# Reordered prologue, waits per gelu piece and later bank release in a two-layer cross-attention kernel

## The chip, the cores and the metric

One Trainium2 chip, one core. The metric is the device time of one execution in microseconds. TensorE is the matmul engine (PE in the profile), VectorE is DVE, ScalarE is ACT, GpSimd is POOL, SyncE is SP. SP and ScalarE issue the transfers of this kernel, each on its own queue.

## The reference

Two cross-attention layers run one after the other on a batch of 4, with 256 query rows, 512 context rows and 256 columns, all float32. Layer 0 has 32 query heads of 8 columns on 8 key heads; layer 1 has 16 heads of 16 and an MLP.

```python
def layer0(x, ctx, mask):                      # 32 heads, 8 key heads
    q, k, v = x @ Wq + bq, ctx @ Wk + bk, ctx @ Wv + bv
    a = softmax(q k^T / sqrt(8) + mask)
    y = (a v) @ Wo + bo + x
    return (y - mean(y)) * rsqrt(var(y) + 1e-6) * gamma + beta

def layer1(x, ctx, keymask):                   # 16 heads
    n = ln(x) * ln1_w + ln1_b
    q, k, v = n @ q_w + q_b, ctx @ k_w + k_b, ctx @ v_w + v_b
    a = softmax(where(keymask, q k^T / sqrt(16), -max))
    h = (a v) @ cproj_w + cproj_b + x
    y = gelu((ln(h) * ln2_w + ln2_b) @ fc_w + fc_b) @ proj_w + proj_b
    return h + y
```

The masks of the inputs hide nothing, but the kernel must handle any mask: it looks at the first mask's largest magnitude at run time and branches on it.

## The kernel before

The work is cut into 24 units of 8 heads each: 16 of layer 0 (four for each batch), then 8 of layer 1 (two for each batch). A unit has 4 steps and a step has 4 slots, so there are 384 slots of scores. In each slot TensorE makes one product of queries and keys (`scores`, L1197, tile sc) of which VectorE takes the row maxima (`maxima`, L922). Eight steps later (LAG, that is LB = 32 slots) it makes the same scores turned around with the maximum subtracted (`shifted`, L1217 in layer 0 and L1223 in layer 1, tile st), ScalarE takes the exponential (`exp`, L1055), and once a step TensorE multiplies by the values (`values`, L1249 and L1252, tile outp). The first 32 slots have only scores, the last 32 only the rest.

The row maxima reach the shifted scores by a way of their own: GpSimd splits them into three bfloat16 parts, TensorE transposes them (piece "m", L1328), ScalarE copies the result (`take_maxima`, L1101), and SP writes it as three more rows of the queries (`max_rows`, L702 and L707).

Everything else is called a dense piece and goes through two shared PSUM banks, `misc[0]` and `misc[1]`: keys and queries (k0, q0, k1_0, k1_1, q1), values (v0 to v3), the turned attention output (o), its transposes (a0, a1) and projections (w0, w1), the normed rows (y1, y2), the MLP's first products (f0 to f3, each a pair of pieces of the inner dimension) and second (p0, p1, one for each half of the rows), the transposed maxima (m), and two that look at masks (flag, all). A planner written in Python, `schedule`, gives each piece a slot and a bank ahead of time. It keeps `bank_free` for each bank, the slot from which it counts as read, set in `finish`; "m" and "o" are its small pieces and go ahead of the others. The choice between the two banks is this:

```python
def next_bank(busy):
    if busy is not None:
        return 1 - bank_of[busy]
    return last_bank if bank_free[last_bank] < bank_free[1 - last_bank] else 1 - last_bank
```

The plan only orders the instructions. On the chip TensorE waits (`take`) until the bank that it writes has been read by its reader, and since TensorE's queue is in order, all that stands behind waits too. After slot 418 (`over`) the planner puts one piece of work in each slot and no longer looks at whether a bank is free, only at which.

The gelu is Gelu_apprx_tanh on ScalarE for batches 2 and 3; for batches 0 and 1 ScalarE and VectorE share it by a tanh (`TANHS`), so that the table need not change.

The prologue: SP loads the context and the transposed input of batch 0, ScalarE's queue loads the weights, the columns of constants (col, and colk with the keys' bias in both halves) and the identity (ident). TensorE runs COLD = 9 warm-up products of ones, then k0, q0, v0 to v3 and flag of batch 0, then WARM = 31 warm-ups. ScalarE waits for `s_const` (POOL's scaled biases) before it reads anything. Keys and queries are split into bfloat16 parts (`split`), written to DRAM (`write_pairs`, L622 and L626) and read back in the layout of the scores (`read0`, L674). In the first 32 slots, every third slot without a dense piece gets FILL = 4 warm-ups.

Of the kernel before, what the change touches and what calls it, by code (L numbers as in the profile page):

```python
# [86 lines left out]
L1_SLOT = L1_FIRST * UNIT_SLOTS  # L87
PV_AT = 1
BURST_AT, BURST = 3, 2
COLD, WARM = 9, 31  # L90
ABS_AT, FLAG_AT = 24, 46
SPACING = 6
EV_AT = 2
# [38 lines left out]
def schedule():  # L132
# [58 lines left out]

    def finish(op, k):
        used[op] = k + 1 + (done == k)
        bank_free[bank_of[op]] = used[op] + (1 if op[0] in ("f0", "f1", "f2", "f3") else 2) + (FULL_AT + 1 if op[0][:2] in ("k0", "q0", "k1", "q1") else 2 if op[0] in ("o", "c0") else 0)

    k, cut, done = 0, -SPACING, None
    while small or large or now:
        row = pieces.setdefault(k, [])
        while small and small[0][0] <= k and (over or bank_free[next_bank(now and now[0])] <= k + 1):
            _, n, b = small.pop(0)  # L200
            start((n, b), now and now[0])
            row.append((n, b, 0))
            finish((n, b), k)
        over = k > LAST_PV
        if k < LB:
            credit = GROUP if k % GROUP == GROUP - 1 else 0
        elif k < L1_SLOT + LB:
            credit = BURST if k % BANKS == BURST_AT else 0
        else:
            credit = 1 if over else 0 if k % BANKS == PV_AT else 2  # L210
        while credit > 0:
            if now is None:
                can = [(due(*op), i, op) for i, op in enumerate(large) if ready(*op) is not None and ready(*op) <= k
                       and (op[0][:2] not in ("k0", "q0", "k1", "q1") or k >= cut + SPACING)]
                if not can or bank_free[next_bank(None)] > k and not over:
                    break
                op = min(can)[2]
                large.remove(op)
                start(op, None)
                now = [op, 0]  # L220
            op, a = now
            row.append((*op, a))
            now[1] += 1
            credit -= 0 if over else 1
            if now[1] == parts_of(op[0]):
                finish(op, k)
                done = k
                if op[0][:2] in ("k0", "q0", "k1", "q1"):
                    cut = k
                now = None  # L230
                if over:
                    break
        k += 1
# [100 lines left out]
def build(nc, xT, x, ctxT, mask, keymask, keymaskT, Wq0, Wk0, Wv, Wo0, Wq1, Wk1, Wc1, fcw, pjw, cols, rows, eye, out):  # L334
    with ExitStack() as ctx:
# [120 lines left out]
            h, t = divmod(c // HALVES, QT) if layer == 0 else divmod(c, QT)  # L456
            return half, h, t

        W_COUNT = (4, 1, 1, 3, 1, 2, 1, 1)
        s_w = [sem(f"weights_in{i}") for i in range(len(W_COUNT))]  # L460
        s_mask = sem("first_mask_in")
        s_mask2 = sem("other_masks_in")
# [186 lines left out]
        def _(sp):  # L649
# [3 lines left out]
            def load_xT(b):  # L653
                sp.dma_start(xTs[:], xT[b:b + 1].rearrange("o (c p) q -> p (o c) q", p=P)).then_inc(s_xT, 16)
# [72 lines left out]

            load_ctx(0)
            load_xT(0)
            sp.wait_ge(s_w[6], 16 * W_COUNT[6])  # L730
            sp.wait_ge(s_w[7], 16 * W_COUNT[7])
            mask_rows = mask.rearrange("b (t p) k -> p (b t) k", p=P)
# [58 lines left out]
        def _(pool):  # L791
# [8 lines left out]
            for l, n in enumerate(("bq0", "bq1")):  # L800
                k = COL[n][0]
                last = pool.tensor_scalar(colq[:, l, :], col[:, k:k + C], SCALE[l], None, ALU.mult)
            k = COL["fcb"][0]
            pool.tensor_scalar(fcbh[:], col[:, k:k + FT], 0.5, None, ALU.mult).then_inc(s_const, 1)

            def masks():

# [44 lines left out]
            for i, (at, _, _) in enumerate(SPLITS):  # L852
                if at == -1 and i >= FIRST:
                    split(pool, chain, i)
            biases()
            pool.tensor_copy(identb[:], ident[:]).then_inc(s_eye, 1)
            masks()
            clamp(0)
# [172 lines left out]
        def _(act):  # L1031
            def load(i, tile, src):
# [1 line left out]

            act.dma_start(wk0[:, 0:C * KF[0]].rearrange("p (c n) -> p c n", c=C),
                          Wk0.rearrange("(c p) n -> p c n", p=P)).then_inc(s_w[6], 16)
            load(7, wq0, Wq0.rearrange("(c p) n -> p c n", p=P))
            for h in range(HALVES):
                load(0, colk[h * HALF:(h + 1) * HALF], cols[0:HALF])
            load(0, col, cols)  # L1040
            load(0, ident, eye)
            load(1, wv, Wv.rearrange("(c p) n -> p c n", p=P))
            act.dma_start(kmcol8[:], keymaskT).then_inc(s_km, 16)
            act.dma_start(kmrow8[:], keymask).then_inc(s_km, 16)
# [130 lines left out]
        def _(pe):  # L1175
# [106 lines left out]
            def dense(n, b, a):  # L1282
# [25 lines left out]
                    o = int(n[-1])  # L1308
                    ins = keys(m, lambda c: wk1[:, c, o * P:(o + 1) * P], b, a)
                elif n == "flag":  # L1310
                    pe.wait_ge(s_w[0], 16 * W_COUNT[0])
                    pe.wait_ge(s_fl, 1)
                    ins = pe.transpose(m[0:1, 0:P], mabs[:, 0:1], ident[:])
                elif n == "all":
# [14 lines left out]
                elif n == "o":  # L1329
                    pe.wait_ge(s_oe, b + 1)  # L1330
                    for i in range(2 * QT):
                        ins = pe.transpose(m[:, i * P:(i + 1) * P], oT[:, b % 2, i * P:(i + 1) * P], ident[:])  # L1332
                elif n in ("a0", "a1"):
                    layer = int(n[1])
                    first = b * NU[layer] + layer * L1_FIRST
                    for k in range(NU[layer]):
                        emptied(pe, first + k, "o")
                    ins = turn(m, att)
                elif n in ("w0", "w1"):
                    if a == 0:  # L1340
                        emptied(pe, b, "a" + n[1])
                    of = u[:, 0, :].rearrange("p (c q) -> p c q", c=C) if (n, b) == ("w1", B - 1) else fT
                    ins = to_model(m, wo0 if n == "w0" else wc1, a, of)
                elif n in ("y1", "y2"):
                    pe.wait_ge(s_z, ZS[n, b] + 1)
                    ins = turn(m, z)
                elif n == "q1":
                    if a == 0:
                        if b == 0:
                            pe.wait_ge(s_w[4], 16 * W_COUNT[4])  # L1350
                        emptied(pe, b, "y1")
                    ins = queries(m, wq1, fT, a)
                elif n[0] == "f":
                    if a == 0:
                        if b == 0:
                            pe.wait_ge(s_w[5], 16 * W_COUNT[5])
                        emptied(pe, b, "y2")
                    k, c = divmod(a, C)
                    o = 2 * int(n[1]) + k
                    ins = pe.matmul(m[:, k * LQ:(k + 1) * LQ], wfc[:, c, o * P:(o + 1) * P], fT[:, c, :],  # L1360
                                    start=c == 0, stop=c == C - 1)
                else:
                    t = int(n[1])
                    if a == 0:
                        await_(pe, s_g, max((gelus(f, c) for f, c in TANHS if c == b), default=0))
                        emptied(pe, b, *(f for f in FC if (f, b) not in TANHS))
                    ins = pe.matmul(m[:, 0:D], g[:, a, t * P:(t + 1) * P], wpj[:, a, :], start=a == 0, stop=a == FT - 1)  # L1367
                if a == parts_of(n) - 1:
                    filled(ins, n, b)
# [5 lines left out]
            def attention(add_mask, first, last):  # L1375
                for k in range(first, last):
# [12 lines left out]
                        values(t - LAG - 1)  # L1389
                    for n, b, a in PIECES.get(k, ()):  # L1390
                        dense(n, b, a)
                    if k < LB and k % GROUP == GROUP - 1 and not PIECES.get(k):
                        for _ in range(FILL):
                            warm()

# [2 lines left out]
                warm()  # L1398
            for n, b, a in PIECES[-1]:
                dense(n, b, a)  # L1400
            for i in range(WARM):
                warm()
            emptied(pe, 0, "flag")
            first_masked = pe.value_load(flag[0:1, 0:1].bitcast(I32))
# [52 lines left out]
```

## Time and profile before

| | |
|---|---|
| Median of 3 runs | 461.2 us |
| All runs | 457.45, 462.22, 461.2 us |
| Profiled execution | 461.0 us, span 459.2 us |
| TensorE busy | 428.1 us (93%) |
| VectorE busy | 310.6 us (68%) |
| ScalarE busy | 300.3 us (65%) |
| Mean granted clock of TensorE | 0.981 |
| First score, first shifted score | 22.11 us, 44.39 us |

### The profile page before, as it was taken

To read this page: it belongs to the slowest core of one execution; us is meant where nothing else is said; L and a number is where in the kernel's file an instruction comes from. 1 tells how busy PE (TensorE), PEld (TensorE's weight loads), DVE (VectorE), ACT (ScalarE), POOL (GpSimd) and SP (SyncE) were. 2 spreads that over 40 slices of the span, in tenths; PEclk is the share of its full clock that TensorE was granted. 3 is DMA by queue.
4 is the path that set the end of the run, shared out by engine and by line. 5 is a ranking of instruction groups with operands and counts; after the bars stand their busy time and mean duration, and the time that the engine had idled before them with its cause. 6 is when DMAs were issued, how large, how long until landed. Compare 5 with 4: busy or idle time off the path is not lost.

```text
span 459.2 us, 7521 instructions
## 1 busy us (share of the span) xinstructions
PE 428.1 (93%) x2701; PEld 195.1 (42%) x2702; DVE 310.6 (68%) x584; ACT 300.3 (65%) x589; POOL 128.5 (28%) x216
## 2 busy tenths in 40 slices
PE   8998999999989999999999999999989999799896
PEld 3444332333223223223233234454555666466685
DVE  5297778777987778788578867787769675531210
ACT  3126777777678876777576776778678558866230
POOL 6333651431443240641234313242201010010100
PEclk9998999999999999799799999999999999999999
DMA  6795594223311135352113327532503000000000
GB/s 192 193 325 170 148 214 154 62 71 59 71 35 28 44 73 127 107 156 92 35 36 104 99 70 200 170 120 105 161 6 107 14 14 2 2 13 13 0 23 27
DMA packets 37675, 41.81 MB, mean 91 GB/s; under 512 B 4384, under 2 KB 32548, under 8 KB 36548
## 3 DMA queue, kind: packets, MB, share of 16 engines
q1 hardware_dynamic: 35276, 39.95, 31.4%
q10 hardware_dynamic: 2360, 1.34, 1.1%
q8 instruction: 24, 0.39, 0.4%
q14 instruction: 15, 0.12, 0.1%
HBM read 25.39 MB, written 15.60 MB: 89 GB/s over the span
## 4 chain that ended last, share of the span: by engine, by line
PE 75%; DVE 9%; ACT 8%; issue 4%; DMA 1%; ACTq 1%; POOL 0%; POOLq 0%; SPq 0%; DVEq 0%
PE sc L1197 14%; PE outp L1249 11%; PE outp L1252 6%; PE st L1217 6%; PE misc L1367 5%; PE st L1223 5%; PE misc L1360 5%; DVE mx L922 5%; ACT pt L1055 4%; PE misc L1280 4%; PE misc L1303 3%; PE misc L1273 3%; PE misc L1267 3%; PE misc L1332 3%; PE misc L1261 2%
## 5 line engine op out<-in xcount | busy, mean ns | idle before, releaser
L922 DVE TENSOR_REDUCE mx<-sc 128x1 f32<-128x512 f32 x384 | 246.1, 684 | 82.1 <-PE sc L1197 81.2
L1055 ACT ACTIVATE pt<-st 128x512 f32<-128x512 f32 x256 | 145.7, 600 | 60.8 <-PE st L1217 59.7
L1055 ACT ACTIVATE pt<-st,kmcol 128x512 f32<-128x512 f32 x128 | 85.4, 690 | 38.7 <-PE st L1223 37.9
L1197 PE MATMUL sc<-stack 48*128 48x512 bf16 (+1 forms) x320 | 106.2, 394 | 4.1 <-DVE mx L922 3.6
L1217 PE MATMUL st<-stack 51*128 51x512 bf16 x256 | 85.7, 395 | 6.0 <-ACT pt L1055 5.2
L1249 PE MATMUL outp<-pt,vs 128*9 128x512 f32 x512 | 69.0, 611 | 0.0
L1197 PEld LDWEIGHTS sc<-stack 48*128 48x128 bf16 (+1 forms) x320 | 22.5, 95 | 75.3 <-DVE mx L922 61.1
L830 POOL CAST mparts<-mx 128x16 bf16<-128x16 f32 x24 | 5.1, 214 | 163.8 <-DVE mx L922 163.5
L1252 PE MATMUL outp<-pt,vs 128*17 128x256 f32 x512 | 34.5, 382 | 0.0
L1360 PE MATMUL misc<-fT,wmlp 128*128 128x256 f32 x128 | 31.6, 381 | 0.9 <-ACT g L1160 0.9
L1217 PEld LDWEIGHTS st<-stack 51*128 51x128 bf16 x256 | 18.6, 93 | 32.3 <-ACT pt L1055 27.7
L1367 PE MATMUL misc<-wmlp,g 128*128 128x256 f32 x128 | 31.2, 380 | 1.0 <-ACT g L1160 1.0
L603 POOL TENSOR_TENSOR pf<-pf,parts 128x512 f32<-128x512 f32 (+1 forms) x18 | 19.4, 1078 | 38.9 <-ACT pf L1089 26.5
L1223 PE MATMUL st<-stack 99*128 99x256 bf16 x128 | 24.5, 274 | 2.1 <-ACT pt L1055 1.3
L1223 PE MATMUL st<-qs,ks 99*128 99x256 bf16 x128 | 24.6, 273 | 1.5 <-ACT pt L1055 0.9
L1360 PEld LDWEIGHTS misc<-fT,wmlp 128*128 128x128 f32 x128 | 22.6, 189 | 4.4 <-ACT g L1160 1.3
L1367 PEld LDWEIGHTS misc<-wmlp,g 128*128 128x128 f32 x128 | 22.8, 190 | 4.0 <-issue 1.4
L1197 PE MATMUL sc<-ks,qs 100*128 100x512 bf16 x64 | 22.3, 383 | 0.4 <-DVE mx L922 0.4
L1027 DVE TENSOR_TENSOR y<-misc,res 128x256 f32<-128x256 f32 x8 | 3.4, 420 | 27.9 <-PE misc L1367 27.9
L1303 PE MATMUL misc<-wv,cxT 128*128 128x320 f32 x64 | 21.1, 455 | 0.8 <-ACT pf L1089 0.7
L605 POOL TENSOR_TENSOR parts<-pf,parts 128x512 bf16<-128x512 f32 (+1 forms) x18 | 19.4, 1076 | 1.4
L1280 PE MATMUL misc<-cxT,wk 128*128 128x256 f32 x64 | 19.3, 423 | 0.0
(105 smaller groups left out, 460.5 us busy)
## 6 DMA issues: line engine op xcount, KB each, us to landing
kd<-parts SPq DMA_DIRECT2D x48, 128.0 KB
qd<-parts SPq DMA_DIRECT2D x45, 128.0 KB
ks<-kd SPq DMA_DIRECT2D x4, 800.0 KB
stack<-kd SPq DMA_DIRECT2D x4, 800.0 KB
stack<-qd SPq DMA_DIRECT2D x6, 384.0 KB, 6.6
cxT<-in_ctxT SPq DMA_DIRECT2D x4, 512.0 KB, 5.3
qs<-qd SPq DMA_DIRECT2D x4, 400.0 KB
stack<-qd SPq DMA_DIRECT2D x4, 400.0 KB
```

The source lines that it names most:

```text
L603: chain.link(eng, eng.tensor_tensor(a, a, p3[:, 0], ALU.subtract))
L922: dve.tensor_reduce(mx[:, n % 2, c:c + 1], sc[k % SR][:], AX.X, ALU.max, negate=True).then_inc(s_sr, 1)
L1055: act.activation(pt[:, s % 3, j, :], stb[k % TR][:], ACT.Exp, bias=bias).then_inc(s_ex, 1)
L1197: ins = pe.matmul(sc[k % SR][:], left, right, start=True, stop=not more)
L1217: ins = pe.matmul(bank[:], keys0(b)[r, kt // 2, u, kt % 2 * P:(kt % 2 + 1) * P], queries0(b)[r, h:h + 2, :], start=True, stop=not more)
L1223: ins = pe.matmul(bank[:, i * LQ:(i + 1) * LQ], keys1(n)[r, h, kt * P:(kt + 1) * P], queries1(n)[r, h, :], start=True, stop=True)
L1249: ins = pe.matmul(to, vs[0][:, b, kt, gs, :], pt[:, s % 3, j, :], start=kt == 0, stop=kt == KT - 1)
L1252: ins = pe.matmul(to[:, i * LQ:(i + 1) * LQ], vs[1][:, b, kt, u * UH + 2 * j + i, :], pt[:, s % 3, j, i * LQ:(i + 1) * LQ], start=kt == 0 ...
L1280: return pe.matmul(m[:, h], w(c), cxT[:, b % 2, c, h], start=c == 0, stop=c == C - 1)
L1303: ins = pe.matmul(m[:, 0:KF[0] + KF[1]], cxT[:, b % 2, a, t * P:(t + 1) * P], wv[:, a, :], start=a == 0, stop=a == C - 1)
L1360: ins = pe.matmul(m[:, k * LQ:(k + 1) * LQ], wfc[:, c, o * P:(o + 1) * P], fT[:, c, :], start=c == 0, stop=c == C - 1)
L1367: ins = pe.matmul(m[:, 0:D], g[:, a, t * P:(t + 1) * P], wpj[:, a, :], start=a == 0, stop=a == FT - 1)
```

## The change

In the prologue, the query weight `wq0` is loaded by SP behind the input instead of by ScalarE's queue; the columns are loaded ahead of the keys' copy of them; the identity gets a signal of its own (`s_w[8]`), which POOL's copy of it and the flag wait for, and is no longer part of the signal `s_w[0]`; `s_const` is given one POOL instruction earlier. The 31 warm-ups become 8, a wait until keys and queries of batch 0 are written, and 14. The fill of the first 32 slots is also put into slots that hold only an "m".

In `schedule`, the bank of p and y pieces counts as read one slot later, and from slot L1_SLOT + LB = 288 on an "m" or "o" waits for the bank's slot itself, where one slot less was enough.

In the output products, p0 waits for each pair of gelu pieces just before it uses it, where it waited for all of them at its start; p1 no longer waits.

```diff
-COLD, WARM = 9, 31
+COLD, WARM = 9, (8, 14)
@@ schedule, finish
-        bank_free[bank_of[op]] = ... else 2 if op[0] in ("o", "c0") else 0)
+        bank_free[bank_of[op]] = ... else 2 if op[0] in ("o", "c0") else 1 if op[0][0] in "py" else 0)
@@ schedule, small pieces
-        while small and small[0][0] <= k and (over or bank_free[next_bank(now and now[0])] <= k + 1):
+        while small and small[0][0] <= k and (over or bank_free[next_bank(now and now[0])] <= k + (k < L1_SLOT + LB)):
@@ signals
-        W_COUNT = (4, 1, 1, 3, 1, 2, 1, 1)
+        W_COUNT = (3, 1, 1, 3, 1, 2, 1, 1, 1)
@@ SP
             load_xT(0)
+            load(7, wq0, Wq0.rearrange("(c p) n -> p c n", p=P))
@@ POOL
+            last.then_inc(s_const, 1)
             k = COL["fcb"][0]
-            pool.tensor_scalar(fcbh[:], ..., ALU.mult).then_inc(s_const, 1)
+            pool.tensor_scalar(fcbh[:], ..., ALU.mult)
...
+            pool.wait_ge(s_w[8], 16 * W_COUNT[8])
             pool.tensor_copy(identb[:], ident[:]).then_inc(s_eye, 1)
@@ ScalarE's loads
-            load(7, wq0, Wq0.rearrange("(c p) n -> p c n", p=P))
+            load(0, col, cols)
             for h in range(HALVES):
                 load(0, colk[h * HALF:(h + 1) * HALF], cols[0:HALF])
-            load(0, col, cols)
-            load(0, ident, eye)
+            load(8, ident, eye)
@@ TensorE, flag
-                    pe.wait_ge(s_w[0], 16 * W_COUNT[0])
+                    pe.wait_ge(s_w[8], 16 * W_COUNT[8])
@@ TensorE, output products
-                    if a == 0:
-                        await_(pe, s_g, max((gelus(f, c) for f, c in TANHS if c == b), default=0))
-                        emptied(pe, b, *(f for f in FC if (f, b) not in TANHS))
+                    f = FC[a // 2]
+                    if t == 0 and a % 2 == 0:
+                        if (f, b) in TANHS:
+                            pe.wait_ge(s_g, gelus(f, b))
+                        else:
+                            emptied(pe, b, f)
@@ TensorE, fill
-                    if k < LB and k % GROUP == GROUP - 1 and not PIECES.get(k):
+                    if k < LB and k % GROUP == GROUP - 1 and all(n == "m" for n, _, _ in PIECES.get(k, ())):
@@ TensorE, warm-ups
-            for i in range(WARM):
+            for i in range(WARM[0]):
+                warm()
+            written(pe, ("k0", 0), ("q0", 0))
+            for i in range(WARM[1]):
                 warm()
             emptied(pe, 0, "flag")
```

## Rows read from the trace of the kernel before

**Rows 1.** The page's table of engines: busy us, share of the span, instructions.

```profile
PE 428.1 (93%) x2701; PEld 195.1 (42%) x2702; DVE 310.6 (68%) x584; ACT 300.3 (65%) x589; POOL 128.5 (28%) x216
```

**Rows 2.** Timeline of the prologue: start, duration, engine, line, operation, idle before.

```profile
6.50 1.99 PE L1273 MATMUL misc<-xTs,wq 128*128 128x256 f32 x8
...
7.56 0.53 POOL L802 TENSOR_SCALAR colq<-col 128x2 f32<-128x2 f32 x2 [2.18 <-DMA ident<-in_eye]
8.04 0.24 POOL L804 TENSOR_SCALAR fcbh<-col 128x8 f32<-128x8 f32 x1
...
8.32 0.47 ACT L1089 ACTIVATE parts<-misc,colk 128x256 bf16<-128x256 f32 x1 [1.03 <-POOL fcbh L804]
...
9.05 0.84 ACT L1085 ACTIVATE parts<-misc,colq 128x256 bf16<-128x256 f32 x2
...
12.65 1.99 ACTq L626 DMA_DIRECT2D qd<-parts  x3
...
15.33 6.85 PE L1373 MATMUL st<-ones 128*128 128x512 bf16 x30
...
16.99 1.97 SPq L674 DMA_DIRECT2D stack<-kd  x3
...
20.85 0.43 SPq L651 DMA_DIRECT2D cxT<-in_ctxT  x1
...
22.11 0.60 PE L1197 MATMUL sc<-stack 48*128 48x512 bf16 x3
...
22.54 9.41 DVE L922 TENSOR_REDUCE mx<-sc 128x1 f32<-128x512 f32 x15 [6.73 <-PE sc L1197]
...
28.62 1.08 PE L1291 MATMUL misc<-cxT,wk 128*64 128x256 f32 x8
```

**Rows 3.** Transfers of the prologue: queue, count, KB, median us from issue to landing.

```profile
wq<-in_Wq ACTq DMA_DIRECT2D x1, 256.0 KB, 5.2
...
stack<-kd SPq DMA_DIRECT2D x2, 48.0 KB, 2.5
...
cxT<-in_ctxT SPq DMA_DIRECT2D x1, 512.0 KB, 6.5
...
wo<-in_Wo SPq DMA_DIRECT2D x1, 256.0 KB, 11.1
```

**Rows 4.** Windows: length, busy PE, PEld, DVE, ACT, POOL, granted clock, DMA.

```profile
37.00:38.00 1.00, 0.50 (x3) 0.18 (x2) 1.00 (x3) 1.00 (x3) 0.44 (x1) 1.00 0.83 294
...
41.00:42.00 1.00, 1.00 (x4) 0.23 (x2) 0.55 (x1) 0.00 (x0) 0.00 (x0) 0.50 0.03 6
...
222.00:223.00 1.00, 1.00 (x7) 0.38 (x4) 0.85 (x2) 0.81 (x2) 0.00 (x0) 0.50 0.00 0
```

**Rows 5.** Timeline, first row maxima and first shifted scores.

```profile
40.09 0.26 ACT L1101 COPY mrows<-misc 48x128 bf16<-48x128 bf16 x1
40.38 1.58 SPq L707 DMA_DIRECT2D stack<-mrows  x2
...
44.39 0.38 PE L1217 MATMUL st<-stack 51*128 51x512 bf16 x1
```

**Rows 6.** Timeline, small transposes that wait for a bank.

```profile
133.62 0.66 PE L1332 MATMUL misc<-ident,oT 128*128 128x128 f32 x4 [0.44 <-ACT fT L1107]
...
334.42 0.24 PE L1328 MATMUL misc<-identb,mparts 128*48 128x128 bf16 x1 [1.25 <-ACT fT L1107]
...
395.40 0.24 PE L1328 MATMUL misc<-identb,mparts 128*48 128x128 bf16 x1 [1.52 <-ACT g L1162]
```

**Rows 7.** Timeline of the end, TensorE's MLP products.

```profile
425.35 1.99 PE L1360 MATMUL misc<-fT,wmlp 128*128 128x256 f32 x8 [0.93 <-ACT g L1160]
...
441.05 7.07 PE L1360 MATMUL misc<-fT,wmlp 128*128 128x256 f32 x32
...
449.14 7.14 PE L1367 MATMUL misc<-wmlp,g 128*128 128x256 f32 x32 [1.02 <-ACT g L1160]
```

**Rows 8.** Timeline, a stop of TensorE ahead of a low clock.

```profile
219.25 0.39 PE L1217 MATMUL st<-stack 51*128 51x512 bf16 x1 [1.10 <-ACT pt L1055]
```

## Prediction before the run

> **What bounds the kernel now.** I read the page's engine table first: TensorE is busy 93% of the span [rows 1], and the chain of waits lies mostly on it. So the kernel is a queue of TensorE instructions, kept full except in a few places, and a change can gain only where TensorE sits idle, runs warm-up products that nobody needs, or runs at the lower of its two clock levels. I then went through the timeline stage by stage. The reader should see four such places.
>
> First, the prologue. The scores begin at 22.11 us, right behind a block of warm-up products (31 of them, 30 on record) that starts at 15.33 and ends at 22.18 [rows 2]. What the scores need is the read-back of the first unit, and it was issued at 16.99. Second, the stretch around 40 us: in 37 to 38 us TensorE is busy half the time, and in 41 to 42 us its granted clock is 0.50, that is 1.2 GHz in place of 2.4 [rows 4]. Third, single stops where a small transposition waits until a shared bank has been read: 1.25 us, 1.52 us and 0.44 us [rows 6]. Fourth, the end: the last output product waits 1.02 us for the last gelu [rows 7].
>
> The profiled execution took 461.0 us (span 459.2 and 1.8 around it); the median of the three runs is 461.2. I take the sum from 461.0.
>
> **Prologue.** Three things change: the query weight is issued on SP's queue behind the context and the queries' input, the small constant columns go ahead of the identity and have their own signal, and the 31 warm-ups become 8, a wait for the first keys and queries to be written, and 14.
>
> The columns: POOL stood 2.18 us waiting for the identity before it could scale the biases, and ScalarE began only at 8.32, released by the fcb step that starts at 8.04 [rows 2]. With the identity out of the signal and the signal given ahead of that step, ScalarE can begin when its table is loaded and the keys' products are there, about 6.8. That alone moves only the keys. The queries set the end: their product starts at 6.50 and takes 1.99, so it is done at 8.49, while ScalarE came to it at 9.05 because it was still at the keys [rows 2]. So at most 0.56 us can be had there, less what the query weight is late. It landed 5.2 us after its issue [rows 3]. It now is issued some 0.4 later, behind 768 KB on its own queue, but without colliding with those. I take 6.7 for the start of the product, 0.2 later than now, which leaves a gain of 0.35; the bounds are 0.55 (no delay) and -0.45 (1 us late, as if it were the last transfer of the opening burst).
>
> The Trainium skill says (DMA: Bandwidth & Descriptors, "Arbitration") that a DMA engine takes turns between the queues for which it has work, a packet at a time. By that the longer SP queue would finish last and the query weight would land about half a microsecond later than now: the gain of 0.35 would be about zero and the sum below 456.8. That rule speaks against this part; no row shows this order of transfers.
>
> From the start of the queries' product to the read-back at 16.99 everything is a chain (two reads by ScalarE, the split on VectorE, three writes issued by ScalarE from 12.65 on, their landing [rows 2]), so the read-back moves from 16.99 to about 16.65. The waiting TensorE instruction has behind it the 14 warm-ups and all scores. 14 products at 6.85/31 = 0.22 us are 3.1 us, to 19.75. The read-back itself: the second of its transfers is issued some 0.65 after the first and lands 2.5 later [rows 3], 3.2 in all, to 19.85. So warm-ups and data arrive together, and the scores start at about 19.85, 2.25 us earlier.
>
> What is late next: the keys of batch 1. TensorE comes to them at 28.62, in slot 11 [rows 2]; their context was issued at 20.85 and landed 6.5 us later [rows 3], at 27.35, a slack of 1.27. The issue moves only with the read-back, to a landing at 27.0, while TensorE would be there at 26.4. It waits 0.6, and the scores behind it wait too. VectorE takes the maxima without a pause in this stretch (15 in 9.41 us [rows 2]), so it has no slack to catch up. **The prologue gives 28.62 - 27.0 = 1.6 us**, between 0.8 (no gain on the chain) and 2.25 (the wait is absorbed).
>
> **The warm-ups beside a row of maxima.** Slot 23 got none because it holds a transposition of maxima; now it gets four. They are 0.9 us of work in a stretch where TensorE waits for VectorE, so they cost nothing. If they keep the clock up, the 3.3 us at 1.2 GHz between 39.9 and 43.2 (five windows, of which one stands in [rows 4]) shrink by half, 1.64. But what is late next is close by: the first shifted scores start at 44.39 and need the maxima, whose transfers SP issues from 40.38 to 41.96, behind ScalarE's copy at 40.09 [rows 5]. With the landing they are there at about 44.0, whatever the clock does. Behind that, VectorE is further ahead, so the next three scores don't wait for it again. **I take 0.8**, between 0 (the maxima hold all) and 1.64.
>
> **Banks given away a slot later.** I followed the planner, bank by bank, from its table of before. In the first layer only one place moves: the output of unit 5 goes from slot 133 to 134 (and the maxima of unit 7 from 137 to 138). In the second: the maxima of unit 20 from 344 to 346, of unit 22 from 377 to 378, of unit 23 from 392 to 393; f1, f2 and f3 of batch 0 one or two slots later, y2 of batches 1 and 2 one later, p1 of batch 0 one later. The three that stall today are among them [rows 6]. Unit 20's bank is then another one, long free: its 1.25 us go, less some 0.25 because f1 of batch 0 moves behind it and leaves a slot that ScalarE paces: 1.0. Unit 23's comes behind a block of value products (1.08 us), but ScalarE, which had to free the bank, is nearly full there, so the work after it can come only some 0.7 earlier. Unit 5's output: 0.35 of 0.44. The maxima have six or seven slots before they are needed, so a slot or two costs nothing; if that cover were gone, TensorE would wait about a slot, 1 us. **Together 2.05**, between 0.5 and 3.2. For the other moves no row shows a wait: zero, at worst -0.3.
>
> **The end.** The last products now wait for each gelu by itself, and only the last pair needs the last gelu. Today the 32 fc products run from 441.05 without a stop and the outputs begin at 449.14 [rows 7]; 32 at 0.2157 are 6.90, so without the wait they would begin at 447.95. That is 1.19 gained. But the planner takes it back. In the last batch p1 of batch 2 now holds its bank to slot 431; f0 of batch 3 frees its own at 430. For f1, in slot 429, the planner compares the two, and where there was a tie (430 and 430) and the other bank was taken, it now chooses f0's bank again. So f1 waits until f0's gelu is read. The same pattern stands in the trace of batch 2: a product behind a gelu in one bank starts with 0.93 us idle ahead of it [rows 7]; from start to start it is 1.09. **Net 0.1**, between 0 and 1.2 (the latter if I have misread the tie).
>
> **Sum.** 1.6 + 0.8 + 2.05 + 0.1 = 4.55, so 461.0 - 4.55 = 456.45; I say 456.5.
>
> **Rivals.**
> *The clock falls elsewhere, or not.* After a stop of 1.10 us at 219.25 [rows 8] the trace has 6.6 us at 1.2 GHz, from 220.8 to 227.5 (one window in [rows 4]), worth 3.3 us. Other stops of 1 us are not followed by one: the 1.02 at the end for example. So it is partly chance whether a stop is followed by such a stretch, and every shift of a few microseconds deals again. The lowest run of before, 457.45, lies 3.55 under the profile, about what this stretch is worth. If it is missing in most runs, 453.2; if another of 3.3 us at half clock comes in (1.6) and the one at 40 us stays (0.8), 458.9. The Trainium skill (TensorE: Matmul & The Clock Gate, Part 1) says that the chip watches TensorE's activity in windows that run freely, not from the kernel's start, and that the point at which the clock changes varies from run to run for that; the uneven stops here agree with it.
>
> *The early start is given back.* The maxima's landing and the context hold everything, and 1.6 + 0.8 shrink to nothing: 458.9. For it: both have under 1.3 us of slack. Against: their issue moves with the same chain.
>
> *Slower: the query weight gets stuck in SP's queue.* Transfers that SP issues behind large ones landed 11.1 us after their issue [rows 3]. If the query weight did, its product would start at 1.7 + 11.1 = 12.8. The scores start 13.15 later (19.85 - 6.7), at 25.95, 3.84 later than now; against the 2.95 of the other parts that is +0.9, 461.9. The point from which it decides is a start of the product after 11.9. Against it: here 768 KB lie ahead, not the 1.5 MB of that row.
>
> **Chances.** Forecast, 454.8 to 458.2: 0.45. No stretch at 220: 0.20. A new stretch, or one kept: 0.18. Start given back: 0.12. Slower than before: 0.05. The range of 8 in 10 takes in the first and most of the next three: 452.8 to 460.2. A measurement here tells about 1% from nothing, 4.6 us: the forecast lies just at that edge (456.6). A little over half of it, all of the second and a few of the others are faster, 0.50; within 1%, 0.46; slower, 0.04.
>
> **What would show it.** Scores start near 19.9 and slot 11 shows a wait for the context near 26.5; the granted clock stays 1.00 at 40 us, and the first shifted scores wait for the maxima's transfer; no stop in front of the maxima of units 20 and 23; a new stop of 0.9 us in front of f1 of the last batch, none before its output products. Wrong would be: a query product later than 7.5, scores at the old time, or a half-clock stretch in a place where before has none.

## The result and the profile after

The changed kernel takes 456.5 us (median of 15 runs, 454.39 to 458.6); beside it on the same chip the kernel before took 459.47 (15 runs, 457.41 to 462.92). The ratio is 0.9927, with an interval from 0.990 to 0.9954: about 3.3 us less (the medians lie 3.0 apart). The profiled execution took 456.5 us, span 454.7, so the two profiles lie 4.5 us apart (461.0 against 456.5), more than the medians do. That difference of about 1.2 us is part of the explanation below. Of the 100 further runs of before, beside the experiments, one was slow and is left out of the ratios.

The page of the changed kernel, the engine table and the granted clock by slice, against [rows 1]. TensorE has 3.4 us less busy time; two of the 40 slices show a clock below 9 tenths.

```profile
PE 424.7 (93%) x2695; PEld 194.1 (43%) x2697; DVE 310.4 (68%) x584; ACT 300.1 (66%) x589; POOL 127.8 (28%) x216
...
PEclk9999999999999999899699999999999999999999
```

The timeline of the changed kernel: the prologue [rows 2], the first shifted scores [rows 5], the transposes that stood before [rows 6], and the end [rows 7]. Line numbers have moved by two to five.

```profile
6.66 1.99 PE L1275 MATMUL misc<-xTs,wq 128*128 128x256 f32 x8
6.99 0.53 POOL L803 TENSOR_SCALAR colq<-col 128x2 f32<-128x2 f32 x2 [1.61 <-DMA colk<-in_cols]
...
8.70 0.84 ACT L1087 ACTIVATE parts<-misc,colq 128x256 bf16<-128x256 f32 x2 [0.30 <-PE misc L1275]
...
11.96 1.90 SPq L622 DMA_DIRECT2D kd<-parts  x3
12.21 1.99 ACTq L626 DMA_DIRECT2D qd<-parts  x3
13.91 0.60 SPq L726 DMA_DIRECT2D wk<-in_Wk  x1
...
16.88 1.97 SPq L674 DMA_DIRECT2D stack<-kd  x3
...
16.96 3.18 PE L1378 MATMUL st<-ones 128*128 128x512 bf16 x14 [0.40 <-DMA qd<-parts]
...
20.18 0.60 PE L1199 MATMUL sc<-stack 48*128 48x512 bf16 x3
...
27.53 1.08 PE L1293 MATMUL misc<-cxT,wk 128*64 128x256 f32 x8 [0.77 <-DMA cxT<-in_ctxT]
...
42.03 0.39 PE L1219 MATMUL st<-stack 51*128 51x512 bf16 x1
...
332.59 0.24 PE L1330 MATMUL misc<-identb,mparts 128*48 128x128 bf16 x1
...
391.72 0.24 PE L1330 MATMUL misc<-identb,mparts 128*48 128x128 bf16 x1 [0.29 <-ACT g L1164]
...
394.48 0.39 PE L1225 MATMUL st<-stack 99*128 99x256 bf16 x2 [1.03 <-ACT pt L1057]
...
436.44 1.89 PE L1362 MATMUL misc<-fT,wmlp 128*128 128x256 f32 x8
...
439.26 5.45 PE L1362 MATMUL misc<-fT,wmlp 128*128 128x256 f32 x24 [0.93 <-ACT g L1162]
...
444.54 7.07 PE L1372 MATMUL misc<-wmlp,g 128*128 128x256 f32 x32
```

The reader should see four things. The scores start at 20.18 in place of 22.11, but 7 us later the keys of batch 1 stop 0.77 us for their context. The 1.25 us ahead of unit 20's maxima are gone, and 1.23 of the 1.52 ahead of unit 23's; 2.8 us behind the latter stands a new stop of 1.03 on the exponential. The 1.02 ahead of the last output products is gone, and 0.93 stands ahead of f1 instead. From the start of f0 to the start of the output products it takes 8.10 us (436.44 to 444.54), where it took 8.09 [rows 7].

Windows of the changed kernel (columns as in [rows 4]), and below them one of the kernel before that [rows 4] doesn't show:

```profile
41.00:42.00 1.00, 0.98 (x5) 0.19 (x3) 0.65 (x2) 0.70 (x3) 0.00 (x0) 1.00 0.05 14
188.00:189.00 1.00, 1.00 (x6) 0.31 (x3) 0.00 (x0) 0.00 (x0) 1.00 (x2) 0.50 0.06 20
219.00:220.00 1.00, 1.00 (x5) 0.13 (x5) 0.32 (x1) 0.29 (x1) 0.13 (x1) 0.50 0.00 0
```

```profile
191.00:192.00 1.00, 1.00 (x6) 0.50 (x6) 0.00 (x0) 0.00 (x0) 1.00 (x2) 0.50 0.03 12
```

The clock stays up at 41 us. It still falls near 188 and 219. The kernel before fell near 191 too, for 6.8 us; I had missed that. In all, TensorE ran at the lower level for about 17 us in the profile of before and 10 us in that of after (2 x (1 - 0.981) x 459.2 and 2 x (1 - 0.989) x 454.7, with the mean granted clocks).

Where the 4.5 us between the profiles come from, read as the start of VectorE's maxima of a slot, and of VectorE's last sum of the output (`y`) (us, after less before):

```
slot                 0      12     24     36     132    156    204    216    336    348    372    383   last y
after - before     -1.93  -1.09  -1.19  -2.38  -2.32  -2.50  -2.28  -2.72  -2.80  -3.73  -3.96  -3.68  -4.68
```

The early start (1.93) loses 0.84 by slot 12 at the context. Slot 24 to 36 gains 1.19: before's low clock near 40 us. Around slots 132 to 156, 0.18: unit 5's output. From there to slot 336 another 0.3, with most of the back and forth between slots 192 and 216, where the low stretch near 190 is the shorter one in after (3.4 us for 6.8); the two differ there by 0.22 in the end. Slot 348: 0.93, unit 20's maxima. The 0.23 that come up to slot 372 have gone again by the last score (slot 383, 3.68). Then the first fc product of the last batch is 4.61 early (436.44 for 441.05): 0.93 at unit 23's maxima. The end itself gives 0.07.

### The profile page after: what moved, and what is told of

Read it like the earlier page. It is cut to its first block, busy times and chain, and to the rows that moved or that the text cites. A ratio compares the mean times of both kernels' runs of the same rounds, so it can differ in the third digit from the quotient of the medians.

```text
span 454.7 us, 7503 instructions
## 1 busy us (share of the span) xinstructions
PE 424.7 (93%) x2695; PEld 194.1 (43%) x2697; DVE 310.4 (68%) x584; ACT 300.1 (66%) x589; POOL 127.8 (28%) x216
## 4 chain that ended last, share of the span: by engine, by line
PE 74%; ACT 9%; DVE 8%; issue 4%; DMA 3%; SPq 1%; ACTq 0%; POOLq 0%; POOL 0%; DVEq 0%
PE sc L1199 14%; PE outp L1251 11%; PE outp L1254 6%; PE st L1219 6%; PE misc L1362 6%; PE misc L1372 5%; PE st L1225 5%; ACT pt L1057 4%; DVE mx L925 4%; PE misc L1275 4%; PE misc L1269 3%; PE misc L1282 3%; PE misc L1334 3%; PE misc L1305 3%; PE misc L1263 2%
## 5 line engine op out<-in xcount | busy, mean ns | idle before, releaser
L1199 PE MATMUL sc<-stack 48*128 48x512 bf16 (+1 forms) x320 | 104.9, 388 | 3.9 <-DVE mx L925 3.3
L1254 PEld LDWEIGHTS outp<-pt,vs 128*17 128x17 f32 x512 | 13.7, 96 | 11.9 <-issue 6.9
```

Of the source, the lines that this page charges most:

```text
L1199: ins = pe.matmul(sc[k % SR][:], left, right, start=True, stop=not more)
L1254: ins = pe.matmul(to[:, i * LQ:(i + 1) * LQ], vs[1][:, b, kt, u * UH + 2 * j + i, :], pt[:, s % 3, j, i * LQ:(i + 1) * LQ], start=kt == 0 ...
```

## Experiments

Twelve kernels were run, each timed beside the kernel before on its chip in five rounds. The first four take one part of the change by itself; then come the end and its bank; then the steps of the prologue and the fill.

Beside each median I give a second figure, the **difference at equal clock**. The runs of one kernel spread over 4 to 6 us, and most of it goes with the mean granted clock: the 99 runs of before have medians of 457.4 at a clock of 0.996, 458.7 at 0.992 and 0.993, 459.6 at 0.989, 460.7 at 0.985, 462.2 at 0.981 and 463.4 at 0.978. The time at the lower level follows from a run's clock and span, 2 x (1 - clock) x span. A straight line through all runs of all kernels, with one constant for each kernel, gives 0.31 us for each us at the lower level; runs scatter about it by 0.62. The difference of two constants is that at equal clock; for 12 runs it is good to about 0.4 (2 x 0.62 / root 12), and the difference of two such kernels to about 0.5. The 0.31 is an average over all places at which the clock falls. For the changed kernel the figure is -3.2.

**1. The prologue alone**

```diff
-COLD, WARM = 9, 31
+COLD, WARM = 9, (8, 14)
...
+            load(7, wq0, Wq0.rearrange("(c p) n -> p c n", p=P))    # on SP, no longer on ScalarE's queue
...
+            last.then_inc(s_const, 1)                               # ahead of fcbh; ident on s_w[8]
...
+            written(pe, ("k0", 0), ("q0", 0))                       # between 8 and 14 warm-ups
```

> The kernel before with the prologue's changes alone (transfers, signals, 8 warm-ups, wait, 14), without the fill in slot 23, the later banks and the waits per gelu. My theory: scores start 1.9 us earlier, 1.1 to 1.2 us of it are left from slot 12 on (the context of batch 1 holds the rest), and the half-clock stretch near 40 us is still there, since TensorE's thin place at slots 21 to 26 is unchanged: about -1.2 us at the end. Rival (the stretch at 40 us went because everything moved, not because of the fill): the granted clock is 1.00 at 39 to 43 us here too and the gain from slot 36 on is 2.4 us. Second rival (start given back): under 0.4 us from slot 36 on.

It took 459.79 (12 runs) against 460.31 (35): ratio 0.9998 (0.9976 to 1.002), at equal clock -0.5. Timeline:

```profile
17.39 1.97 SPq L674 DMA_DIRECT2D stack<-kd  x3
...
20.81 0.60 PE L1199 MATMUL sc<-stack 48*128 48x512 bf16 x3 [0.17 <-DMA stack<-kd]
...
27.86 1.08 PE L1293 MATMUL misc<-cxT,wk 128*64 128x256 f32 x8 [0.47 <-DMA cxT<-in_ctxT]
```

The maxima stand 1.30 us early in slot 0, 0.76 in slot 12, 0.85 in slot 24, 2.02 in slot 36. So the early start and the wait for the context are both there without the rest of the change, and so is the gain of 1.17 near 40 us, which I had put down to the fill. The gain near 40 us is clock, so the 0.5 at equal clock is to be held against the 0.85 of slot 24, and agrees with it within its 0.4.

**2. The fill alone**

```diff
-                    if k < LB and k % GROUP == GROUP - 1 and not PIECES.get(k):
+                    if k < LB and k % GROUP == GROUP - 1 and all(n == "m" for n, _, _ in PIECES.get(k, ())):
```

> The kernel before with the four warm-ups in slot 23 alone. My theory: nothing changes up to slot 24, the granted clock is 1.00 at 40 to 43 us, and from slot 36 on the kernel is 1.0 to 1.3 us earlier (not the whole 1.7 that the stretch is worth, because the first row maxima land when they did). Rival (the fill is not what keeps the clock): the half-clock stretch at 40 us stays and the gain is 0.

460.4 (12 runs): ratio 0.9992 (0.9972 to 1.0011), at equal clock +0.3. Windows:

```profile
41.00:42.00 1.00, 1.00 (x6) 0.68 (x4) 1.00 (x3) 0.66 (x1) 0.00 (x0) 1.00 0.05 14
46.00:47.00 1.00, 1.00 (x3) 0.78 (x3) 0.41 (x1) 0.31 (x1) 0.86 (x2) 0.50 0.36 90
```

The clock stays up at 41 us and falls at 46. Slot 36 is 0.09 early, slot 48 is 0.28 late.

**3. The banks alone**

```diff
-        ... else 2 if op[0] in ("o", "c0") else 0)
+        ... else 2 if op[0] in ("o", "c0") else 1 if op[0][0] in "py" else 0)
...
-        ... (over or bank_free[next_bank(now and now[0])] <= k + 1):
+        ... (over or bank_free[next_bank(now and now[0])] <= k + (k < L1_SLOT + LB)):
```

> The kernel before with the planner's two changes alone, so with p0 of the last batch still waiting for all gelus. My theory: 0.1 us at slot 136, 0.9 at the maxima of unit 20, 0.7 at those of unit 23, and at the end a loss of about 1.0, since f1 of the last batch now waits in the bank of f0 and the wait ahead of p0 is still there: 0.7 us faster in all. Rival (the tie costs nothing, since f1's wait is only moved from the wait of p0): the outputs' start keeps its distance to the first fc product, 8.1 us, and the sum is 1.7 us faster.

460.74 (12 runs): ratio 1.0019 (0.9997 to 1.0042), at equal clock 0.0. Its timeline and its windows:

```profile
43.55 0.58 PE L1217 MATMUL st<-stack 51*128 51x512 bf16 x2 [0.37 <-DMA stack<-mrows]
...
394.93 0.39 PE L1223 MATMUL st<-stack 99*128 99x256 bf16 x2 [1.03 <-ACT pt L1055]
...
438.50 1.89 PE L1360 MATMUL misc<-fT,wmlp 128*128 128x256 f32 x8
...
447.79 7.14 PE L1367 MATMUL misc<-wmlp,g 128*128 128x256 f32 x32 [1.02 <-ACT g L1160]
```

```profile
41.00:42.00 1.00, 1.00 (x5) 0.79 (x6) 1.00 (x3) 0.39 (x1) 0.00 (x0) 1.00 0.03 6
...
396.00:397.00 1.00, 1.00 (x12) 0.19 (x4) 0.00 (x0) 0.52 (x1) 0.00 (x0) 0.50 0.00 0
```

In its trace (slots compared as above) unit 20's stop gives 0.93 and unit 5's output 0.17, as in the changed kernel. From f0 to the output products it takes 9.29 us in place of 8.09: the new choice of bank costs 1.20 where the old wait is still there. Two lines matter for the clock. Up to slot 133 this kernel's instructions are those of before, and its clock is 1.00 at 41 us where before's profile has 0.50 [rows 4]: that stretch comes and goes without any change. And behind the new stop of 1.03 us the clock falls at 396, a place where no other profile here has it low. In this execution that stretch of 3.4 us costs 1.6: from one block of value products to the next it takes 6.20 us (395.25 to 401.45), where the profiles of before and after take 4.59.

**4. The waits per gelu piece alone**

```diff
-                    if a == 0:
-                        await_(pe, s_g, max((gelus(f, c) for f, c in TANHS if c == b), default=0))
-                        emptied(pe, b, *(f for f in FC if (f, b) not in TANHS))
+                    f = FC[a // 2]
+                    if t == 0 and a % 2 == 0:
+                        if (f, b) in TANHS:
+                            pe.wait_ge(s_g, gelus(f, b))
+                        else:
+                            emptied(pe, b, f)
```

> The kernel before with the waits per gelu piece alone, on the plan of before. My theory: all is the same up to the first fc product of the last batch, and the first output product comes 6.9 us after it in place of 8.1: 1.1 to 1.2 us faster, more than this part gave in the whole change (0.1). Rival (the last gelu is late for the last pair too, or the next bank is): the wait moves to a later piece and the gain is under 0.4 us.

457.88 (12 runs): ratio 0.9943 (0.9916 to 0.997), at equal clock -1.35. Timeline and window:

```profile
438.85 7.07 PE L1360 MATMUL misc<-fT,wmlp 128*128 128x256 f32 x32
445.75 7.07 PE L1370 MATMUL misc<-wmlp,g 128*128 128x256 f32 x32
```

```profile
41.00:42.00 1.00, 1.00 (x5) 0.79 (x5) 1.00 (x3) 0.48 (x1) 0.00 (x0) 1.00 0.03 6
```

f0 to the output products: 6.90 us, 1.19 less than before. Without the planner's change nothing takes this back. Most of the rest of the 2.4 us between the medians is clock: 8.4 us at the lower level on average, 11.4 in before.

**5. The changed kernel with the bank of the last batch mended.** The extra slot for p and y holds only while there is something left of the slots of scores, so that at the very end the old tie is back.

```diff
-        ... else 1 if op[0][0] in "py" else 0)
+        ... else 1 if op[0][0] in "py" and k <= LAST_PV else 0)
```

> The changed kernel, with the extra slot for the banks of y and p pieces given only up to slot 418, so that f1 of the last batch goes to the other bank again. My theory: all is as in the changed kernel up to the first fc product of the last batch, the outputs start 6.9 us after it in place of 8.1, and the kernel is 1.1 to 1.2 us faster than the changed one, about 0.990 of the kernel before. Rival (something else holds the end): the distance stays near 8 us and the time with it.

455.48 (11 runs) against 459.64 (34): ratio 0.991 (0.988 to 0.994), at equal clock -4.1, 0.9 below the changed kernel. Timeline:

```profile
437.06 7.07 PE L1362 MATMUL misc<-fT,wmlp 128*128 128x256 f32 x32
443.97 7.07 PE L1372 MATMUL misc<-wmlp,g 128*128 128x256 f32 x32
```

All 32 fc products in one block, no stop ahead of f1, and 6.91 us to the outputs.

**6. Banks and waits together, on the old prologue; and the same with the mended bank.** The first is the diffs of 3 and 4, the second adds that of 5.

> The kernel before with the planner's changes and the waits per gelu, without the prologue's changes and the fill. My theory: the banks give 0.9 at the maxima of unit 20, 0.75 at those of unit 23 and 0.2 at slot 136, the end gives nothing (8.1 us from the first fc product of the last batch to the first output product, as before): 1.8 us, 0.996 of the kernel before. Rival (the banks give nothing in time, as the run with the banks alone seemed to say: its stops only move to ScalarE): under 0.5 us.

> The same with the tie mended (the extra slot for y and p only up to slot 418). My theory: 6.9 us from the first fc product to the first output product, so 3.0 us faster than before, 0.9935, and 1.2 faster than the run beside it. Rival: as there, plus 1.2.

457.68 (12 runs) against 459.65 (31): ratio 0.9958 (0.9932 to 0.9984), at equal clock -1.8. And 457.35 (12 runs): ratio 0.9936 (0.9909 to 0.9963), at equal clock -3.4. f0 to the outputs takes 8.10 and 6.90 us. So the banks with the waits are worth in time what the trace of after shows for them, 1.99 us (0.18 at unit 5's output, 1.81 from slot 336 to the first fc product of the last batch), and the choice of bank 1.2 in the trace and 1.6 in the time, the same within 0.5.

**7. The changed kernel with the 31 warm-ups in one block again**

```diff
-COLD, WARM = 9, (8, 14)
+COLD, WARM = 9, 31
...
-            written(pe, ("k0", 0), ("q0", 0))
```

> The changed kernel with the 31 warm-ups in one block again and without the wait for keys and queries; transfers and signals as changed. My theory: the block ends at 14.9 + 31 times 0.22 = 21.7, so scores start there, 0.4 us earlier than before and 1.1 to 1.6 later than in the changed kernel; the wait for the context of batch 1 is gone, so slot 12 is 0.4 earlier than before and some 0.7 are lost against the changed kernel. Rival (the start is taken back further on whatever it is): slot 36 on as in the changed kernel, and the same time within 0.2.

457.21 (12 runs): ratio 0.9938 (0.9912 to 0.9963), at equal clock -1.95, 1.2 more than the changed kernel. Timeline:

```profile
15.14 6.85 PE L1378 MATMUL st<-ones 128*128 128x512 bf16 x30
...
17.59 1.97 SPq L674 DMA_DIRECT2D stack<-kd  x3
...
21.92 0.60 PE L1199 MATMUL sc<-stack 48*128 48x512 bf16 x3
...
28.42 1.08 PE L1293 MATMUL misc<-cxT,wk 128*64 128x256 f32 x8
```

The scores start 0.19 earlier than before, and the context's wait is gone with the early start.

**8. The changed kernel with the query weight on ScalarE's queue again**

```diff
-            load(7, wq0, Wq0.rearrange("(c p) n -> p c n", p=P))    # SP, behind load_xT(0)
...
+            load(7, wq0, Wq0.rearrange("(c p) n -> p c n", p=P))    # ScalarE's queue, ahead of col
```

> The changed kernel with the query weight on ScalarE's queue again, behind the key weight and ahead of the columns. My theory: its product starts at 6.5 as before in place of 6.66, ScalarE's first read comes at 7.9 to 8.3 because the columns are late again, and the read-back is issued within 0.3 us of where the changed kernel has it: no difference in time. Rival (the move to SP's queue is what brings the prologue's gain): the read-back 0.5 us or more later.

455.99 (8 runs): ratio 0.991 (0.9876 to 0.9944), at equal clock -3.1, as the changed kernel. Timeline:

```profile
7.09 1.99 PE L1275 MATMUL misc<-xTs,wq 128*128 128x256 f32 x8
...
17.51 1.97 SPq L674 DMA_DIRECT2D stack<-kd  x3
...
28.20 1.08 PE L1293 MATMUL misc<-cxT,wk 128*64 128x256 f32 x8 [0.85 <-DMA cxT<-in_ctxT]
```

The query product came 0.43 later than in the changed kernel's profile, and the time is none the worse. It did not wait for its weight: that was issued at 1.27 and landed 5.05 later, at 6.3, and the keys' product ahead of it took 1.77 us where the changed kernel's profile has 1.34. The read-back came 0.63 later (17.51 for 16.88), the rival's sign and not the 0.3 of my theory; but the same order as in the changed kernel has it anywhere from 16.71 to 17.59 (below), and the time speaks against the rival.

**9. The changed kernel with the next context issued earlier**

```diff
             read0(0, 0, 1, s_stu)
-            read0(0, 1, UG, s_st0[0])
             load_ctx(1)
+            read0(0, 1, UG, s_st0[0])
```

> The changed kernel, with the context of batch 1 issued ahead of the read-back of units 1 to 3 (four transfers later on SP's queue). My theory: the wait of 0.77 us for this context in slot 11 goes, slot 12 is 1.9 us earlier than before in place of 1.1, and about 0.8 us of it is left at the end. Rival (the first row maxima hold the start whatever the context does): slot 12 is 0.8 us earlier, but the first shifted scores start when they did, 42.0 us, and nothing is left.

457.31 (12 runs): ratio 0.9949 (0.9917 to 0.9982), at equal clock -2.9. Timeline:

```profile
18.86 0.59 SPq L651 DMA_DIRECT2D cxT<-in_ctxT  x1
...
20.89 0.60 PE L1199 MATMUL sc<-stack 48*128 48x512 bf16 x3
...
27.39 1.08 PE L1293 MATMUL misc<-cxT,wk 128*64 128x256 f32 x8
```

The wait is gone: slot 0 stands 1.22 early and slot 12 still does. In this execution the read-back was issued at 17.57, though, 0.7 later than in the changed kernel's profile, and its clock was low for 3.4 us near 46 us. No gain in the time.

**10. Both: the mended bank and the early context**

> The changed kernel with both: the tie at the end mended and the context of batch 1 issued earlier. My theory: the two places are far apart, so they add: 1.9 us faster than the changed kernel, about 0.988 to 0.989 of the kernel before. Rival (the context's gain is taken back by the row maxima): 1.1 us faster than the changed kernel.

456.3 (12 runs, 452.74 to 458.49): ratio 0.9922 (0.9891 to 0.9953), at equal clock -4.3, so 1.1 below the changed kernel, the rival's figure. Its profile has the shortest span of all, 452.7: scores at 20.09, slots 0 and 12 both 2.02 early, 6.91 us from f0 to the outputs. Against 5 alone, the 0.2 at equal clock is nothing that can be told apart, and the plain ratios stand the other way round.

**11. The changed kernel without the fill in slot 23**, the condition of 2 put back.

> The changed kernel without the four warm-ups in slot 23. My first theory (the fill keeps the clock up near 40 us): half-clock stretches there in most runs, 0.8 to 1.3 us slower than the changed kernel. Rival, which the four parts speak for (three profiles without the fill had none there, and the one with the fill alone had one at 45.6 us): such stretches are chance, the sum of half-clock time in the runs is spread as in the changed kernel, and the time is within 0.4 us of it.

456.48 (12 runs): ratio 0.993 (0.9902 to 0.9958), at equal clock -2.9. Window:

```profile
41.00:42.00 1.00, 1.00 (x5) 0.54 (x3) 1.00 (x3) 0.61 (x1) 0.00 (x0) 1.00 0.31 103
```

The clock stays up at 41 us without the fill too, and the time is that of the changed kernel.

## Why the prediction came out as it did

The forecast was 456.5 and the median is 456.5, but that the number fits is luck: two errors cancel in it. The sum of 4.55 started from one profiled execution of 461.0; the median of 99 runs of before is 459.7. And the sum held 0.8 for a step that does nothing and 0.5 too much for the prologue: 461.0 - 4.55 and 459.7 - 3.2 both come to 456.5. At the 1% bound the result, 0.7% faster, is "within 1%", to which I gave 0.46, less than to "faster"; this came from the 461.2 of three runs, 1.5 above the median that more runs gave.

**Prologue: right in kind, 1.6 predicted, 1.1 in the profile.** The term that was mis-sized is the chain from the queries' product to the read-back. ScalarE did come to the queries 0.35 earlier (8.70 for 9.05) and issued the last writes 0.44 earlier, but the read-back moved by 0.11 only, because the writes landed no sooner: TensorE, waiting for them, shows 0.40 on "DMA qd". That is 0.24 of the 0.5 that are missing; the rest lies at the context of batch 1, which took 6.65 us to land (6.51 in before), and whose product started 0.14 after that.

The prediction let the landing follow the issue at a fixed distance, and said of the earlier columns that they move "only the keys". The keys' writes are what moved most. The kernel before has

```profile
12.74 2.14 SPq L622 DMA_DIRECT2D kd<-parts  x3
...
14.92 0.64 SPq L726 DMA_DIRECT2D wk<-in_Wk  x1
```

and in after SP issues these last three writes of the keys 0.78 earlier and the next key weight behind them 1.01 earlier (11.96 and 13.91), while ScalarE's three writes of the queries come 0.44 earlier. In the seven profiles in which SP's last write is issued ahead of ScalarE's last, the read-back is issued 3.31 to 4.03 us behind ScalarE's last, and the next key weight 0.27 to 0.57 behind it; in the seven others, the six with the old order and 10, these are 3.00 to 3.18 and 0.93 to 0.95. That these transfers hold up the queries' writes is a reading of this; no run moved them apart.

In the eight profiles with the new order of signals and columns the read-back was issued anywhere from 16.71 to 17.59, in the six with the old one at 16.82 to 17.18: on the whole not earlier. So the reordering of transfers and signals gives nothing that can be seen (7, which has it without the shorter warm-up, stands at -1.95, and 6, which has neither, at -1.8); the gain is the shorter warm-up. Undoing that alone (7) takes back 1.2 of the changed kernel's 3.2 at equal clock, and 1.00 in the trace at slot 24 (0.19 early for 1.19). By itself (1) the prologue showed 0.5 at equal clock and 0.85 at slot 24: both times agree with their traces within their uncertainty.

**What is late next: right.** The wait for the context of batch 1 was to be 0.6 near 26.5; it is 0.77, ending at 27.53, and costs 0.84. Issuing the context earlier (9, 10) removes the wait. In the trace of 10 its 0.8 us are still there at slot 144 (3.30 early, against 2.38 in 5), but the time doesn't show them: 9 stands 0.3 above the changed kernel and 10 0.2 below 5. Where they go is open.

**The fill: this step failed.** "If they keep the clock up" was the condition, and the runs don't bear it out: the clock near 40 us stays up without the fill in 1, 3, 4 and 11, two of which (3 and 4) run just what before ran up to there. In the fourteen profiles a low stretch begins near 40 us in two of the seven without the fill (before and the second kernel of 6) and in none of the seven with it, and near 45 us in one without (the first kernel of 6) and two with it (2 and 9). So the 1.2 us between the two profiles at slot 36 are real in those two executions and not shown to be a property of the change. Whether the fill alters how often the stretch comes isn't settled; in time it does nothing that can be seen: at equal clock the fill alone gave +0.3, leaving it out +0.2.

What the prediction put behind the fill was right in kind and too late by half a microsecond: the maxima's transfer does hold the first shifted scores when the clock stays up. In 3, with ScalarE's copy of the maxima at 40.11 (40.09 in before), they start at 43.55 behind a wait for that transfer, and in 4 at 43.33, not at 44.0. In after, the copy itself came 1.18 earlier with the early start (38.91), no such wait is left, and the shifted scores start 2.36 earlier than in before (42.03 for 44.39).

**Banks: right.** Unit 20: 1.0 predicted, 0.93 measured. Unit 23: 0.7, and 0.93, with ScalarE as what is late next (the new 1.03 on the exponential). Unit 5's output: 0.35, and 0.18. Together 1.99 (0.05 is lost between) for 2.05, and the time of the banks with the waits on the old prologue (6) agrees with it, 1.8. One thing is open: the banks alone (3) should have gained 0.79 (1.99 less 1.20) and gained 0.0 at equal clock. In its profile the low stretch at 396 cost 1.6, where 3.4 us at 0.31 are 1.05, so 0.5 of it would go there in executions with that stretch; how many of its runs have it, no trace shows.

**The end: right, to 0.1 us.** The wait per gelu is worth 1.19 (4: 6.90 for 8.09), and the tie in the planner's choice takes it back: 8.10 with both, 9.29 with the tie alone, 6.91 with the tie mended. The mended version (5) is the fastest with a time to show for it, some 0.9 us (give or take 0.5) below the changed kernel at equal clock.

**The clock rival.** I gave 0.38 to a stretch more or less. That is what the runs do: seven of the changed kernel's 15, with a clock of 0.992, have a median of 455.2, the six with 0.989 one of 457.0, and the two below that 458.1 and 458.6. In the profiles of this study the low clock begins near 40 to 46, 152 to 155, 186 to 190, 217 to 221, 270 to 272 and, once, 395 us, in differing choices from execution to execution. A stop of 1.10 us on ScalarE's exponential stands near 216 to 219 in all fourteen, and the clock falls behind it in ten. The Trainium skill (TensorE: Matmul & The Clock Gate, Part 1) says that the windows of the gate run freely and the point of change varies for that; one stop that is followed by a low stretch in some executions only agrees with it, without showing it.

**The slower rival, and the rule on queues.** The query weight landed 4.7 us after its issue, against 5.2 [rows 3], and its product started at 6.66 (predicted 6.7; 6.58 to 6.92 in the other profiles with the weight on SP's queue, 6.41 to 7.09 in those with it on ScalarE's). It landed at 6.4 to 6.7 us in the seven profiles with SP's queue and at 6.3 to 6.5 in the seven with ScalarE's, on average 0.2 later. The Trainium skill's turn-taking between queues (DMA: Bandwidth & Descriptors, "Arbitration"), from which I had worked out half a microsecond more, is not refuted by that, but of the half microsecond 0.2 was seen.

## What to carry to other kernels

A sum made against one profile inherits that execution's luck: count first how long the clock is low in it, compare that with the clock of the timed runs, and leave out gains that rest on a low stretch which no instruction of the change explains. A wait per piece gains only if the pieces before it are not held up by the same engine; where a planner breaks a tie between buffers, a change of a due time by one slot can undo the gain, and following that tie found it. When the start is brought forward, look for the transfer that was timed to the old start, and for other transfers that move forward with it.

## What was not expected of the hardware

A microsecond of TensorE's lower clock costs 0.31 us here, not the 0.5 by which I had priced it; single places differ: near 40 us, 3.4 us at 1.2 GHz made 1.2 us between the two profiles, at 396 us in (3) 1.6. Moving a 256 KB weight from one issuing queue to another, behind 768 KB, made it land only 0.2 us later, though it was issued 0.46 later (1.73 for 1.27). The read-back at the start of the kernel is issued at times that differ by 0.9 us (16.71 to 17.59) between executions of one order of transfers, over twice the 0.35 that this order was forecast to bring.
